# Attention in two parts, with products of zeros on TensorE: one stage of a six-stage kernel

### What is the reference?

```python
q, k, v = projections of layernorm(x), split into 16 q heads, 8 k heads, 8 v heads of 16
q, k = q * cos + rotate_half(q) * sin, k * cos + rotate_half(k) * sin
def features(x):                       # per head and position
    x = x / max(sqrt(sum(x * x)), 1e-6)
    p = x @ R.T                        # 16 -> 8 angles
    return concat(sin(p), cos(p)) / sqrt(16)
kv  = einsum('bhsf,bhsd->bsfd', features(k), v)    # summed over heads, per position
out = einsum('bhsf,bsfd->bhsd', features(q), kv)
x = x + out.reshape(b, s, 256) @ Wo.T + bo
```

### What does the change do?

The loop of six passes is taken apart into two parts. In the first all four pairs are projected, rotated, measured and turned into angles, with PE one projection ahead; in the second come scores and outputs pair by pair, with the last turning of features between them. The power on POOL becomes a square root on ACT and a reciprocal on DVE; ACT loads its tables by tiny activations ahead of use. Spread keys and values get two buffers each, the second for values laid over `W1`. Scores move to banks 3 and 4 of PSUM. `keep_busy` multiplies zeros by zeros, 512 columns a product, into a bank nobody reads: seven per pair around the turning of rotated tiles, six more ahead of the first scores, and one ahead of every fourth output product. The cuts left out of this diff are the moved waits and the split of the load queue's loop.

```diff
+        KB2 = at.take(4 * OCT, OCT, NKV)
...
+        KBS = [KB, KB2]
+        VBS = [VB, W1[:, :, :].rearrange("p j c -> p (j c)")[:, 0:4 * OCT * P].bitcast(fp32).rearrange("p (n c) -> p n c", c=P)]
...
             def phases(i):
...
+                dve.wait_ge(sem("a_norm"), i + 1)
+                dve.reciprocal(ANI, ANI).then_inc(sem("a_inv"), 1)
...
+            rotated(0)
+            measured(0)
+            for i in range(1, PAIRS - 1):
+                rotated(i)
+                phases(i - 1)
+                measured(i)
+            rotated(PAIRS - 1)
+            measured(PAIRS - 1)
+            phases(PAIRS - 2)
+            spread_keys(0)
+            phases(PAIRS - 1)
+            keep_scores(0)
+            spread_keys(1)
+            keep_scores(1)
...
+            for m in range(PAIRS):
+                add_out(m)
...
-            for i in range(PAIRS):
-                pool.wait_ge(sem("a_ssm"), i + 1)
-                if i:
-                    pool.wait_ge(sem("a_ph"), i)
-                pool.tensor_tensor(ANI, ANS, mhalf[:, 0:2 * NQK], ALU.pow).then_inc(sem("a_inv"), 1)
...
+            def roots(i):
+                act.wait_ge(sem("a_ssm"), i + 1)
+                if i:
+                    act.wait_ge(sem("a_ph"), i)
+                act.activation(ANI, ANS, ACT.Sqrt).then_inc(sem("a_norm"), 1)
...
+            def measured(i):
+                if i:
+                    act.wait_ge(sem("a_norm"), i)
+                act.activation(warm[:, 0:1], ones[:, 0:1], ACT.Sqrt)
+                roots(i)
+                keep_rotated(i)
+
+            def sines(i):
+                if i:
+                    act.wait_ge(sem("a_feat"), i)
+                act.activation(warm[:, 1:2], ones[:, 0:1], ACT.Sin)
+                features(i)
+
+            first, second = range(0, OCT // 2), range(OCT // 2, OCT)
+            squares(0)
+            measured(0)
+            squares(1)
+            sines(0)
+            measured(1)
+            squares(2)
+            spread_values(0, first)
+            sines(1)
+            measured(2)
+            squares(3)
+            spread_values(0, second)
+            measured(3)
+            keep_features(0)
+            sines(2)
+            sines(3)
+            spread_values(1, first)
+            keep_features(1)
+            spread_values(1, second)
+            keep_out(0)
+            keep_features(2)
+            spread_values(2, first)
+            spread_values(2, second)
+            keep_out(1)
...
             def outputs(i):
...
+                pe.wait_ge(sem("a_ph"), PAIRS)
                 for n in range(2 * OCT):
-                    mm = pe.matmul(ps[:, 0, n * 2 * NH:(n + 1) * 2 * NH], VB[:, n, :],
+                    if n % 4 == 0:
+                        keep_busy(5, 1)
+                    mm = pe.matmul(ps[:, 0, n * 2 * NH:(n + 1) * 2 * NH], VBS[i % 2][:, n, :],
                                    SSZ[:, i % 2, n, :, :].rearrange("p k h -> p (k h)"), start=True, stop=True)
                 mm.then_inc(sem("a_out"), 1)
+
+            def keep_busy(bank, n):
+                for _ in range(n):
+                    pe.matmul(ps[:, bank, :], zerob[:, 0:P], zerob[:, :], start=True, stop=True)
...
+            def turned(i):
+                keep_busy(0, 4)
+                turn_rotated(i)
+                keep_busy(0, 3)
+                angles(i)
+
             project(0)
...
+            project(1)
+            turned(0)
+            project(2)
+            turned(1)
+            project(3)
+            turned(2)
+            keep_busy(0, 4)
+            turn_features(0)
+            turned(3)
+            keep_busy(0, 2)
+            scores(0)
+            turn_features(1)
+            outputs(0)
+            scores(1)
+            turn_features(2)
+            outputs(1)
+            scores(2)
+            turn_features(3)
+            outputs(2)
+            scores(3)
+            final(0)
+            outputs(3)
             final(1)
...
+            regroup_values(0)
+            regroup_values(1)
+            regroup_features(0)
+            regroup_features(1)
+            regroup_values(2)
+            regroup_features(2)
+            regroup_features(3)
+            regroup_values(3)
```

More of the change, by code:

```diff
@@ L639, in macaron, with load_features @@
         ATT_LOADS = 6 + NKV
+        KBS = [KB, KB2]
+        VBS = [VB, W1[:, :, :].rearrange("p j c -> p (j c)")[:, 0:4 * OCT * P].bitcast(fp32).rearrange("p (n c) -> p n c", c=P)]
+        def load_features(eng, i, j):
+            eng.dma_start(QKR[:, i % 2, j, :].rearrange("p (t e) -> p t e", t=OCT),
+                          feat[i, :, :, :].rearrange("t n (h e) -> (n h) t e", e=HD)[j * P:(j + 1) * P, :, :]
+                          ).then_inc(sem("qk_loaded"), 16)
         def att_vector(dve):
@@ L680, in lengths @@
                 if i:
-                    dve.wait_ge(sem("a_inv"), i)
+                    dve.wait_ge(sem("a_norm"), i)
                 dve.tensor_reduce(ANS, RSQ.rearrange("p a (h e) -> p (a h) e", e=HD), AX.X,
@@ L705, in spread_keys @@
                 dve.wait_ge(sem("a_qkt"), i + 1)
-                if i:
-                    dve.wait_ge(sem("a_s"), i)
-                dve.tensor_tensor(KB, QKT[:, i % 2, :, NH:NQK].unsqueeze(2).broadcast_to([P, 4 * OCT, OCT, NKV]),
+                if i > 1:
+                    dve.wait_ge(sem("a_s"), i - 1)
+                dve.tensor_tensor(KBS[i % 2], QKT[:, i % 2, :, NH:NQK].unsqueeze(2).broadcast_to([P, 4 * OCT, OCT, NKV]),
                                   MKT.unsqueeze(1).unsqueeze(3).broadcast_to([P, 4 * OCT, OCT, NKV]),
@@ L719, in keep_scores @@
                     part = slice(half * SP, (half + 1) * SP)
-                    ins = dve.tensor_copy(SSZ[part, i % 2, :, half, :].rearrange("p (a n) h -> p a n h", a=2),
-                                          ps[part, 6:8, 3 * P:HALF].rearrange("p a (n h) -> p a n h", h=NH))
+                    ins = dve.tensor_copy(SSZ[part, i % 2, :, half, :],
+                                          ps[part, 3 + i % 2, 0:DIM].rearrange("p (n h) -> p n h", h=NH))
                 ins.then_inc(sem("a_sev"), 1)
@@ L728, in att_vector, with add_out, rotated @@
             dve.wait_ge(sem("a_xf"), 2)
[L729 to L742, removed]
+            def add_out(m):
                 dve.wait_ge(sem("y_ready"), m + 1)
-                vs.wait(dve)
                 vs.step(dve.tensor_tensor(X[:, 2 * m:2 * m + 2, :], ps[:, 1 + m, :].rearrange("p (a d) -> p a d", a=2),
                                           X[:, 2 * m:2 * m + 2, :], ALU.add))
+            def rotated(i):
+                bias(i)
+                values(i)
+                rotate(i)
+            def measured(i):
+                lengths(i)
+                add_bias(i)
+            rotated(0)
[12 more added lines that the diff above has]
+            keep_scores(1)
+            spread_keys(2)
+            keep_scores(2)
+            spread_keys(3)
+            keep_scores(3)
+            vs.wait(dve)
+            for m in range(PAIRS):
+                add_out(m)
             vs.wait(dve)
@@ L781, in att_scalar @@
                                ACT.Copy).then_inc(sem("a_xf"), 1)
-            act.activation(warm[:, 0:1], ones[:, 0:1], ACT.Sin)
             act.wait_ge(sem("a_made"), 1)
@@ L809, in spread_values @@
                 act.wait_ge(sem("v_loaded"), 16 * (i + 1))
-                if i:
-                    act.wait_ge(sem("a_out"), i)
+                if i > 1:
+                    act.wait_ge(sem("a_out"), i - 1)
                 for t in places:
-                    ins = act.activation(VB[:, :, t * HD:(t + 1) * HD], VR[:, i % 2, :, :], ACT.Copy, scale=MVT[:, t:t + 1])
+                    ins = act.activation(VBS[i % 2][:, :, t * HD:(t + 1) * HD], VR[:, i % 2, :, :], ACT.Copy, scale=MVT[:, t:t + 1])
                 ins.then_inc(sem("a_vbd"), 1)
@@ L828, in keep_features, with measured @@
                                ACT.Copy).then_inc(sem("a_qkt"), 1)
[L830 to L842, removed]
+            def measured(i):
+                if i:
[32 more added lines that the diff above has]
+            keep_out(1)
+            keep_features(3)
+            spread_values(3, first)
+            spread_values(3, second)
+            keep_out(2)
+            keep_out(3)
         def att_tensor(pe):
@@ L885, in scores @@
                 pe.wait_ge(sem("a_kb"), i + 1)
-                if i:
-                    pe.wait_ge(sem("a_sev"), i)
+                pe.wait_ge(sem("a_rots"), PAIRS)
+                if i > 1:
+                    pe.wait_ge(sem("a_sev"), i - 1)
                 for n in range(2 * OCT):
@@ L890, in scores @@
                         g = 2 * n + half
-                        at_ = 3 * P + (n % OCT) * NH
-                        mm = pe.matmul(ps[half * SP:(half + 1) * SP, 6 + n // OCT, at_:at_ + NH],
-                                       KB[:, g, :, :].rearrange("p t g -> p (t g)"), QKT[:, i % 2, g, 0:NH],
```

(18 more changed lines are left out.)

### Where does the old version spend its time?

The page is one execution under the profiler, slowest core; times in us unless marked ns, Lnnn a source line. Parts: engine busy times, 40 slices in busy tenths (PEclk is TensorE's granted clock), DMA queues, the critical chain, the costliest instruction groups (busy, mean ns, idle before and its releaser), DMA issues. The chain is left out here.

```text
span 1035.5 us, 18188 instructions
## 1 busy us (share of the span) xinstructions
PE 876.7 (85%) x5308; PEld 705.4 (68%) x5344; DVE 801.4 (77%) x1292; ACT 604.4 (58%) x1038; POOL 340.8 (33%) x292
## 2 busy tenths in 40 slices
PE   4836576978598737999999999999999999999695
PEld 3734366856487525777777777877777777777485
DVE  5994543289854564999999999999999999998654
ACT  2511322134364246787777777877777777777373
POOL 2334333033366402323232232332232323232374
PEclk9976665689699669999999999999999999999898
DMA  5001522010000122222222222222222222221001
GB/s 198 0 22 40 77 42 36 1 61 0 1 1 0 41 52 73 81 67 88 66 82 74 77 78 77 80 79 74 73 81 73 81 73 82 73 74 41 0 1 41
DMA packets 71619, 58.52 MB, mean 57 GB/s; under 512 B 37344, under 2 KB 53472, under 8 KB 71456
## 3 DMA queue, kind: packets, MB, share of 16 engines
q1 hardware_dynamic: 71584, 58.08, 19.2%
HBM read 53.61 MB, written 4.46 MB: 56 GB/s over the span
## 5 line engine op out<-in xcount | busy, mean ns | idle before, releaser
L1567 DVE SCALAR_TENSOR_TENSOR arena<-ps,arena 128x511 f32<-128x511 f32 (+2 forms) x192 | 143.2, 746 | 27.4 <-ACT arena L1405 12.0
L1513 POOL TENSOR_TENSOR HL<-arena,HH 128x512 fp32r<-128x512 f32 x64 | 84.4, 1319 | 222.0 <-ACT HH L1397 182.0
L1531 POOL TENSOR_TENSOR arena<-arena 128x512 f32<-128x512 f32 x64 | 83.3, 1302 | 215.7 <-ACT arena L1446 215.7
L1586 DVE TENSOR_TENSOR arena<-arena 128x384 f32<-128x384 f32 (+2 forms) x192 | 127.3, 718 | 16.2 <-ACT arena L1441 16.2
L1330 PE MATMUL ps<-arena 128*128 128x256 f32 x512 | 127.4, 391 | 0.2 <-DVE arena L1617 0.2
L1575 DVE TENSOR_TENSOR arena<-arena 128x512 f32<-128x512 f32 x128 | 118.0, 923 | 0.0
L1275 PE MATMUL ps<-XH,HH 128*128 128x512 f32 x256 | 112.8, 441 | 3.6 <-POOL HL L1513 3.6
L1411 ACT ACTIVATE arena<-ps 128x512 f32<-128x512 f32 x128 | 76.0, 594 | 65.5 <-PE ps L1295 65.3
L1330 PEld LDWEIGHTS ps<-arena 128*128 128x128 f32 x512 | 91.6, 188 | 19.6 <-issue 5.3
L424 PE MATMUL ps<-XH,ring 128*128 128x512 f32 x224 | 91.9, 410 | 14.8 <-DVE arena L518 12.1
L1275 PE MATMUL ps<-XL,HH 128*128 128x512 f32 x256 | 101.1, 395 | 0.0
(11 more groups left out here) (211 smaller groups left out, 1914.7 us busy)
## 6 DMA issues: line engine op xcount, KB each, us to landing
arena<-in_w_zx SPq DMA_DIRECT2D x64, 256.0 KB, 2.9
arena<-cs_rows SPq DMA_DIRECT2D x64, 256.0 KB
arena<-in_w_out SPq DMA_DIRECT2D x64, 128.0 KB, 8.7
W<-in_w SPq DMA_DIRECT2D x1, 2304.0 KB, 10.2
arena<-in_w_gu SPq DMA_DIRECT2D x1, 1536.0 KB, 15.1
feature_rows<-arena SPq DMA_DIRECT2D x8, 192.0 KB, 2.6
arena<-feature_rows SPq DMA_DIRECT2D x24, 64.0 KB, 3.0
X<-in_x SPq DMA_DIRECT2D x1, 1024.0 KB, 5.8
```

What stands on the lines that cost most here:

```text
L1513: pool.tensor_tensor(WL[:, u % 2, :, :], WZX[:, u % 2, :, :], WH[:, u % 2, :, :].bitcast(fp32), ALU.subtract).then_inc(sem("m_wl"), 1)
L1531: pool.tensor_tensor(YA[:, back, :], YA[:, back, :], YQ[:, u % 2, :], ALU.add).then_inc(sem("m_ya"), 1)
L1567: dve.scalar_tensor_tensor(CV[:, u, s:SEQ], ps[:, BX, 0:SEQ - s], CVP[:, ds(t.tile(front, u), 1), TAPS - 1 - s:TAPS - s].squeeze(1), CV[:, ...
L1586: ins = dve.tensor_tensor(XW[:, u, lo:lo + n, :].rearrange("p c (h e) -> p c h e", h=2), blocks(XTK[:, u, 0:n * P]), D6[:, front, lo:lo + ...
```

### How fast was the old version?

| | before |
|---|---|
| time, median of 3 runs | 1033.58 us (1033.27 to 1034.3) |
| the profiled execution: its time, its span | 1037.25 us, 1035.5 us |
| mean granted TensorE clock | 0.895 of full speed |
| PE, DVE, ACT, POOL busy, share of the span | 85%, 77%, 58%, 33% |
| attention, first projection to last addition | 83.1 to 208.9 us of the span |

### What did the forecast say?

No engine was taken to bound attention, only its order: part one, set by DVE, ends near 128 us; part two, set by PE, near 171, some 38 us sooner. Forecast 996 us, between 984 and 1012; faster with 0.95.

### What happened to the run time?

Faster: a run takes 2.6% less time than it did.

The changed kernel took 1009.78 us, the median of four runs (1005.45 to 1010.13), beside 1033.94 us for the kernel before: a ratio of 0.9743 with a 95% interval of 0.9719 to 0.9767, or 24.2 us less.

What follows compares the result with a forecast made beforehand.

Steps and rivals of the forecast that it cites:

- The stage is bound by its order, not by an engine, and only the stage changes: Attention, 87.4 to 208.2 us of the profile: no engine bounds it; the change acts only there, everything behind should only shift.
- Part one goes by DVE at some 10 us a pass: Attention's first part: DVE's 10.7 us less some 3 us, plus waits for turned tiles; four passes from 87.4 end near 128 us.
- Putting the power away frees 8.4 us of chain: In attention's passes, POOL's power of 8.4 us gives way to ACT's root and DVE's reciprocal, well under 1 us.
- The zeros and the denser order keep the clock up: Attention's second part, set by PE: clock high most of the time, 9 us a pair, 36 us in all.
- the 13 us that I had written for the low clock: Attention's second part: a pair's scores, outputs, transposes and products of zeros take about 13 us at PE's low clock.
- where I had 43: Attention's second part, from near 128 to near 171 us: four pairs, 36 us, then final products of 6.2 us or less.
- the way to the other side that I had named: Attention at low clock throughout: passes 15 us, pairs 13, zeros pure cost; stage ends about 211 us, kernel 1036; slower: 0.03.
- the price that I had written for the high clock: Attention's second part: a pair, with its transposes and products of zeros, takes 7.5 us at PE's high clock.

### Why the prediction held for the order and missed the clock

The main cause of the gain is the new order of the work (its second buffers and moved banks included, which no run took apart), together with the root on ACT that it gives room to. With the power -1/2 put back on POOL in the new order, the kernel took 1020.5 us, 1.3% less than before; with the root it took 1009.8 us, 2.6% less. The root alone in the old order gave nothing (ratio 0.9993, interval 0.9978 to 1.0009): there the angles on PE, or PE's turning of the regrouped features, came no earlier. The products of zeros are no part of the gain: with all of them left out the kernel took 1004.5 us.

Point by point:

- *The stage is bound by its order, not by an engine, and only the stage changes.* Right of the old order. Between first bias and last addition the stage fell from 121.5 to 91.4 us in the profiles, and what follows took 827 us in both.
- *Part one goes by DVE at some 10 us a pass and takes about 41 us.* The mechanism was right; the time was 32.6 us. A full pass took 8.6 us, and the first and the last are not full passes, because the phases of a pair are done in the next one. The waits for the turned tiles that were counted into a pass did not come: from its first bias to its first spreading of keys DVE stood still once, for 0.95 us.
- *Putting the power away frees 8.4 us of chain, at a cost well under 1 us.* The cost was right: the root took 0.24 us and the reciprocal 0.45 us. The gain came only in the new order, and not in full: DVE's rotation of the next pair hides half of the power; with the power put back a pass took 12.1 us in place of 8.6.
- *The zeros and the denser order keep the clock up, a pair of part two takes 9 us.* This is the step that failed. The granted clock was 0.50, the lower of its two levels (1.2 of 2.4 GHz), from about 122 to 162 us, though the profile has PE busy 10.00 of each 10 us in the later part of it (142 to 162 us), its weight loads 9.6; a pair took 12.9 us, close to the 13 us that I had written for the low clock. Part two took 58.9 us where I had 43. So half of the way to the other side that I had named came true, the low clock in part two; the other half, part one at 15 us a pass and the low clock, did not. In the profile the clock fell at the end of the first pair's scores, 32 products of 16 columns with no zeros among them. It did not rise again in the blocks of 32-column outputs, with four products of zeros each, but with the final products of 256 columns. The Trainium skill ("TensorE: Matmul & The Clock Gate", Part 1) puts the gate down to how busy the PE has been recently, and has it at 2.4 GHz once the engine has been kept busy; this trace differs, with a PE that has no gap in the profile from 142 to 162 us at 1.2 GHz, and the trace decides here.

That the clock is what was missed, and what it is worth, is shown by the kernel with eight more products of zeros in each pair's scores and three more ahead of the first: part two at a clock of 1.00, a pair in 9.6 us, 997.1 us in all (ratio 0.9628), against 1009.8 us (ratio 0.9743). Less those eight, two of which took 0.53 us there, a pair comes to about 7.5 us by this estimate, which is the price that I had written for the high clock: the price was right, but not that the clock would be up. With four more in each pair's scores and none more ahead of them, one program took 990.5 us once and 1016.3 to 1017.3 us three times. In one of the long executions the trace has the clock at 0.50 from 130 to 170 us; the short one left only its mean clock, 0.945 beside 0.916 to 0.919. In the change as made twelve of the sixteen zeros between the outputs were paid at half speed, some 0.40 us each from their start to the outputs behind them (123.79 to 124.19 us), and the last four 0.22 us. With the sixteen alone left out the kernel took 1004.8 us, though the intervals of the two ratios overlap.

The total came out as 24 us in place of 38. In the profiles part one was 8 us better than forecast and part two 16 us worse. That the time still lay inside the range of 984 to 1012 us was in part luck: with part one as forecast, the two misses would not have offset each other, and the time would have been about 1018 us, an estimate from these numbers. The two medians are 7.6 us closer than the profiled pair; in which stage the executions of one kernel differ was not tried.

### What carries over to other kernels?

Products that only keep TensorE's clock up have to be tried out with the clock in view, stretch by stretch. Here eight more in each pair's scores made the kernel faster (997.1 us); too few were worse than none (1009.8 us with none in the scores, 1016 to 1017 us in three of four executions with four more, 1004.5 us without any at all), as they were paid at the low clock. Before making an operation cheaper, look at what comes next behind the same wait: here taking out 8.4 us four times gave nothing until the order was changed. And read the clock beside the busy share: a PE that the profile has busy 100% of a window can be at half speed (10.00 of 10 us at a clock of 0.50).

### What did the runs show of the hardware?

A PE that the profile has busy without a gap can stay at the low clock. In the changed kernel the granted clock was 0.50 for about 40 us of 16- and 32-column fp32 products, with one 512-column product of zeros ahead of every fourth output and none among the scores. In the kernel that also had one for every four scores, and three more ahead of the first, it was 1.00 through the whole of part two.

A change of ACT's function table cost the chain nothing in part one, where it lay in ACT's own slack: DVE's full pass has no wait in it. The timeline of the changed kernel (L848 the sine, L861 the table and a tiny activation):

```profile
97.90 0.84 ACT L848 ACTIVATE arena<-arena 128x768 f32<-128x768 f32 x1 [2.95 <-DVE arena L712]
...
98.77 1.28 ACT L861 ACT_TABLE_LOAD   x1
...
100.06 0.20 ACT L861 ACTIVATE warm<-ones 128x1 f32<-128x1 f32 x1
```

From the end of the sine to the next activation it is 1.32 us. The Trainium skill ("ScalarE: Activation LUTs", What ACT_TABLE_LOAD costs) gives about 1283 ns for the load, with which the trace agrees, and about 2.66 us for a whole switch with its drain; no such second part stands between these rows.
